# Attention heads issued in pairs on TensorE: scores of two heads, then transposes of two heads two pairs behind

## The chip, the cores and the metric

One Trainium2 chip, one of its cores. The metric is device time in microseconds (us) of one execution; the median of several runs is compared. Instructions of the engines are called PE (TensorE matmuls), PEld (its weight loads), DVE (VectorE), ACT (ScalarE), POOL (GpSimd) and SP (SyncE, which issues the DMAs).

## The reference, cut to what matters

One transformer block on x[8, 256, 128] in float32: an attention layer with 16 heads of width 8 and a bias by relative position, then a feed-forward layer of 8 experts of which each token takes two.

```python
h = _layernorm(x) * (1 + ca) + sa
Q, K, V = proj(Wq, bq), proj(Wk, bk), proj(Wv, bv)        # 16 heads of width 8
scores = einsum('bhqd,bhkd->bhqk', Q, K) / sqrt(8) + rel_bias_matrix
attn = softmax(scores, axis=-1)
out = einsum('bhqk,bhkd->bhqd', attn, V)
x = x + ga * (out @ Wo.T + bo)
h = _layernorm(x) * (1 + cb) + sb
# per expert: h @ W1.T, silu, @ W2.T, added where the token's top two hold the expert
x = x + gb * ffn(h)
```

## The kernel before

Every engine has its own program; semaphores tie them together. The order of the work on each engine is written out by hand: `batches(engine, head_step)` calls `head_step(b, h, own, prev, nxt)` for the 16 heads h of each of the 8 batches b (batches 1 to 6 in a hardware loop). At step h an engine does head h of batch b (`own`), the tail of batch b-1 (`prev`) and the front of batch b+1 (`nxt`), all at fixed places in h. After them `CLOSING` steps empty the pipeline, and further steps lie between the first products of the expert layer (`expert_step`, 32 steps per group of 512 tokens, 4 groups).

The life of one head:

- PE, scores: 2 matmuls (L1093, 32 partitions of `stack`, 256 columns) into `score_bank[h % 2]`. Head h uses strip h % 4 of 32 rows of the array.
- DVE, z = scores + bias and its maximum (L666, 2 instructions), into a ring of 4 slots.
- POOL, w = maximum - z (L444, 2 instructions), into a ring of 4 slots.
- PE, 4 transposes of w (L1000) into `turned_bank`, three heads behind the scores.
- ACT, probs = exp(-turned) (L897, one instruction), into a ring of 8.
- PE, once for four heads, values: 8 matmuls `v_wide` x `probs` (L1118, each 32 columns wide, four strips of columns) into `pv_bank`. A float32 matmul leaves two records in the trace, so these are 16 records.
- per eight heads: ACT copies the result to `o_sb` (L904), PE turns it (L1000), DVE divides by the sums (L677, L683), which makes `attn`.

Around this, once in a batch: PE makes Q and K (L1013) and V (L1135), spreads Q and K into `stack` (L1028, 4 x 2 matmuls), turns `normed`, `attn` and `gated_t` (L1000), and applies Wo (L1149). ACT evacuates these (`qk` L852, `qk_parts` L863, `stack` L869, `attn_t` L927, `gated_t` L934) and prepares one expert's weights per batch (`squares` L911 and L915, `w_hi` L920 and L922). ACT does them in program order between the exponentials: `squares` in steps 5 and 6 (two each) and 7, `w_hi` in 7 and 12, `qk_parts` in step 10.

What holds PE back in its order: scores of head n wait for z of head n-2 (`s_z`), transposes wait for w (`s_w_sub`) and for the exponential of the head two before (`s_p`), values wait for the exponential of the fourth head of their quad (`s_p`).

Of the kernel before, what the change touches and what calls it, by code (L numbers as in the profile page):

```python
# [13 lines left out]
P = 128  # L14
# [29 lines left out]
def adaln_block_kernel(nc, x, w_in_out, columns, rel_ext, gate_v, gate_g, gate_b, w1_v, w1_in_hid, w2_v,  # L44
# [7 lines left out]
    HT = 4  # L52
# [17 lines left out]
    with ExitStack() as ctx:  # L70
# [7 lines left out]
        score_bank, turned_bank = bank[0:2], bank[2:4]  # L78
        pv_bank, ot_bank, front_bank, tail_bank = bank[4:8]
# [39 lines left out]
        w = sb("w", [P, ZR, QT, S])  # L119
# [56 lines left out]
        normed2 = sb("normed2", [P, GT, D])  # L176
# [115 lines left out]
        CLOSING = 3  # L292

        def batches(engine, head_step):
# [10 lines left out]
            for h in range(CLOSING):  # L305
                head_step(B, h, False, True, False)

# [87 lines left out]
        def _(pool):  # L395
# [38 lines left out]
            def head_step(b, h, own, prev, nxt):  # L434
# [4 lines left out]
                ready, turned = counted(pool, n + 1), counted(pool, n - ZR + 1)  # L439
# [3 lines left out]
                for qt in range(QT):  # L443
                    sub = pool.tensor_scalar(w[:, h % ZR, qt, :], z[:, h % ZR, qt, :], -1.0,  # L444
                                             z_max[:, h % ZR, qt:qt + 1], ALU.mult, ALU.add)
# [42 lines left out]
        def _(dve):  # L488
# [165 lines left out]
            def head_step(b, h, own, prev, nxt):  # L654
                n = b * H + h
                if own:
# [6 lines left out]
                    for qt in range(QT):  # L663
# [3 lines left out]
                            z[:, h % ZR, qt, :], score_bank[h % 2][:, qt * S:(qt + 1) * S],  # L667
# [4 lines left out]
                if (prev and h == 6) or (own and h == 14):  # L672
                    pair = b * PAIRS + (h - 6) // 8 - 1
                    m = PAIRS - 1 if h == 6 else 0
                    turned = ot_bank[:, 0:S].rearrange("p (t j c) -> p t j c", t=QT, j=HT)
# [3 lines left out]
                    if h == 14:  # L679
                        at_least(dve, s_aT_ps, b)  # L680
# [43 lines left out]
                if nxt and h == 7:  # L724
# [34 lines left out]
                if own and not nxt:  # L759
# [5 lines left out]
                    if h == 6:  # L765
# [4 lines left out]
                    if h == 10:  # L770

                        dve.wait_ge(s_sq, B * (HC + 1))
# [71 lines left out]
        def _(act):  # L844
# [42 lines left out]
            def head_step(b, h, own, prev, nxt):  # L887
                if own and h < QUADS - 2:
                    evacuate_stack(b, h + 1)
                if (own and h >= 3) or (prev and h < 3):  # L890
                    n = b * H + h - 3
                    slot = (h - 3) % PR

                    act.wait_ge(s_t, n + 1)
                    if slot % HT == 0:
                        at_least(act, s_pv, b * QUADS + (h - 3) // HT - 1)
                    act.activation(probs[:, slot, :, :],  # L897
                                   turned_bank[(h - 3) % 2][:, :].rearrange("p (k q) -> p k q", k=QT),
                                   ACT.Exp, scale=-1.0).then_inc(s_p, 1)
                if (prev and h == 3) or (own and h == 11):  # L900
                    pair = b * PAIRS + (h - 3) // 8 - 1
                    act.wait_ge(s_pv, 2 * (pair + 1))
                    at_least(act, s_oT, pair)
# [365 lines left out]
```

## Time and profile before

| | us |
|---|---|
| median of 3 runs | 414.91 (411.15 to 415.88) |
| profiled execution, span of its instructions | 411.7 |
| attention, from the first scores to the last transposes | about 13 to 214 |
| one batch in the hardware loop | 24.4 |
| expert layer | about 214 to 411 |

The profiled execution's own time is its span, 411.7 us; nothing outside it is recorded. The time of a batch is the distance between the same instruction in two following batches. The granted clock is that of TensorE as a share of 2.4 GHz.

### The profile page before, as it was taken

What the parts mean: (1) busy time and instruction counts of PE and PEld (TensorE: products, weight loads), DVE (VectorE), ACT (ScalarE), POOL (GpSimd) and SP (SyncE); (2) the same over time, 40 slices, a digit from 0 to 9 for tenths busy, and PEclk for the clock granted to TensorE, in tenths of its full rate; (3) what the DMA queues carried; (4) which work ended last, traced back from release to release, by engine and by line L of the source; (5) the groups of instructions that cost most, each with busy time, mean ns of one, the idle gap of its engine ahead of it and who ended that gap; (6) DMA issues with size and microseconds to landing.
All of it is one profiled execution on the core that took longest, in us unless ns stands there. A gap on an engine that the chain in (4) does not pass through costs nothing.

```text
span 411.7 us, 9018 instructions
## 1 busy us (share of the span) xinstructions
PE 400.0 (97%) x2401; PEld 297.0 (72%) x2401; DVE 330.7 (80%) x1117; ACT 306.8 (75%) x557; POOL 191.9 (47%) x330
## 2 busy tenths in 40 slices
PE   8799999999999999999999999999999999999993
PEld 7566666766766766766667878787878878788882
DVE  4747778787887877877976798889898988988884
ACT  2347586776858677685768978898889878888883
POOL 5546677677767768676850122122212221221224
PEclk9758999999999999999999999999999999999998
DMA  8910111101111110111004000320002200131000
GB/s 243 336 53 1 54 53 51 51 14 37 51 51 51 51 41 10 51 51 53 0 2 175 33 0 2 103 103 27 0 1 104 102 25 0 37 144 53 0 0 26
DMA packets 18919, 23.07 MB, mean 56 GB/s; under 512 B 1192, under 2 KB 15536, under 8 KB 17872
## 3 DMA queue, kind: packets, MB, share of 16 engines
q1 hardware_dynamic: 18896, 22.80, 17.0%
q8 instruction: 10, 0.16, 0.2%
q14 instruction: 13, 0.11, 0.1%
HBM read 21.68 MB, written 1.11 MB: 55 GB/s over the span
## 4 chain that ended last, share of the span: by engine, by line
PE 93%; DVE 3%; ACT 2%; issue 1%; POOL 0%; POOLq 0%; DVEq 0%; ACTq 0%
PE bank L1000 24%; PE bank L1196 20%; PE bank L1184 20%; PE bank L1093 14%; PE bank L1118 8%; PE bank L1028 2%; PE bank L1013 2%; DVE normed L593 1%; PE bank L1135 1%; PE bank L1149 1%; PE bank L1070 1%; DVE h_lo L790 0%; DVE h_hi_rest L785 0%; DVE band L815 0%; DVE qk_parts L526 0%
## 5 line engine op out<-in xcount | busy, mean ns | idle before, releaser
L444 POOL TENSOR_SCALAR w<-z,z_max 128x256 f32<-128x256 f32 x256 | 128.7, 514 | 62.2 <-issue 52.6
L666 DVE CUSTOM_DVE_ANT_0 z<-bank,band 128x256 f32<-128x256 f32 x256 | 98.1, 420 | 43.0 <-issue 33.4
L963 ACT ACTIVATE z<-bank,cols,w_scale 128x512 f32<-128x512 f32 x128 | 99.3, 777 | 21.5 <-PE bank L1184 21.1
L897 ACT ACTIVATE probs<-bank 128x512 f32<-128x512 f32 x128 | 76.3, 597 | 50.7 <-PE bank L1000 49.1
L1000 PE MATMUL bank<-ident,w 128*128 128x128 f32 x512 | 86.9, 294 | 0.3 <-ACT probs L897 0.3
L482 POOL TENSOR_TENSOR band<-band 128x512 f32<-128x512 f32 x24 | 32.7, 1364 | 107.8 <-DVE band L815 107.8
L1000 PEld LDWEIGHTS bank<-ident,w 128*128 128x128 f32 x512 | 55.7, 144 | 18.4 <-issue 1.7
L1093 PE MATMUL bank<-stack 32*128 32x256 f32 x256 | 65.7, 336 | 0.8 <-ACT stack L869 0.5
L1093 PEld LDWEIGHTS bank<-stack 32*128 32x128 f32 x256 | 38.9, 189 | 28.3 <-issue 18.6
L790 DVE TENSOR_TENSOR h_lo<-z,qk_parts 128x512 fp32r<-128x512 f32 x64 | 43.7, 690 | 18.0 <-ACT qk_parts L970 17.2
L790 DVE TENSOR_TENSOR h_lo<-z,h_hi_rest 128x512 fp32r<-128x512 f32 x64 | 55.8, 906 | 2.2 <-ACT h_hi_rest L970 1.5
L1184 PE MATMUL bank<-stack,w_hi 128*128 128x512 f32 (+1 forms) x128 | 51.7, 404 | 0.1
L1184 PE MATMUL bank<-x_lo,w_hi 128*128 128x512 f32 (+1 forms) x128 | 50.5, 394 | 0.0
L1184 PE MATMUL bank<-stack,w_lo 128*128 128x512 f32 (+1 forms) x128 | 50.2, 393 | 0.0
L1196 PE MATMUL bank<-h_lo,w_hi 128*128 128x512 f32 x128 | 50.2, 392 | 0.0
L1118 PE MATMUL bank<-probs,v_wide 128*32 128x256 f32 x512 | 35.1, 393 | 0.0
L1184 PEld LDWEIGHTS bank<-stack,w_hi 128*128 128x128 f32 x128 | 24.0, 188 | 5.8 <-ACT z L963 0.7
L1184 PEld LDWEIGHTS bank<-stack,w_lo 128*128 128x128 f32 x128 | 24.0, 187 | 5.6
L1196 PEld LDWEIGHTS bank<-h_lo,w_hi 128*128 128x128 f32 x128 | 24.0, 188 | 5.2
L1184 PEld LDWEIGHTS bank<-x_lo,w_hi 128*128 128x128 f32 x128 | 24.1, 188 | 4.9
L1196 PE MATMUL bank<-h_hi_rest,w_hi 128*128 128x512 f32 x64 | 25.5, 399 | 0.7 <-DVE h_lo L790 0.7
L978 ACT ACTIVATE band<-bank,cols,w_scale 128x512 f32<-128x512 f32 (+1 forms) x33 | 24.9, 757 | 1.7 <-PE bank L1196 1.7
(134 smaller groups left out, 598.2 us busy)
## 6 DMA issues: line engine op xcount, KB each, us to landing
probs<-mask_rows SPq DMA_DIRECT2D x8, 1024.0 KB, 4.7
w_raw<-in_w_v_dram SPq DMA_DIRECT2D x16, 256.0 KB, 2.9
band<-in_rel_ext_dram SPq DMA_DIRECT2D x4, 768.0 KB, 8.2
w_t<-in_w_in_hid_dram SPq DMA_DIRECT2D x8, 256.0 KB, 2.7
w_t<-in_w_hid_out_dram SPq DMA_DIRECT2D x8, 256.0 KB, 3.1
x_sb<-in_x_dram SPq DMA_DIRECT2D x1, 896.0 KB, 6.5
out_dram<-x_sb SPq DMA_DIRECT2D x3, 256.0 KB, 2.3
wmod_sb<-in_wmod_dram SPq DMA_DIRECT2D x1, 384.0 KB, 3.6
```

The lines of the kernel that those rows point to most:

```text
L444: sub = pool.tensor_scalar(w[:, h % ZR, qt, :], z[:, h % ZR, qt, :], -1.0, z_max[:, h % ZR, qt:qt + 1], ALU.mult, ALU.add)
L482: pool.tensor_tensor(summed, summed, masked[:, e % 2, :], ALU.add).then_inc(s_sum, 1)
L666: last = dve.tensor_tensor_reduce(z[:, h % ZR, qt, :], score_bank[h % 2][:, qt * S:(qt + 1) * S], band[:, h, last_key:last_key + S][:, ::- ...
L790: dve.tensor_tensor(h_lo[:, t % HR, :], hidden[:, t % HR, :], h_hi[t % HR].bitcast(F32), ALU.subtract).then_inc(s_hlo, 1)
L897: act.activation(probs[:, slot, :, :], turned_bank[(h - 3) % 2][:, :].rearrange("p (k q) -> p k q", k=QT), ACT.Exp, scale=-1.0).then_inc(s ...
L963: act.activation(hidden[:, t % HR, :], bank[t % 2][:, :], ACT.Silu, bias=cols[:, C_B1 + t:C_B1 + t + 1], scale=w_scale[:, e, t % HC:t % HC ...
L978: act.activation(y_out[:, e % 2, part], bank[2 + e % 2][:, part], ACT.Identity, bias=cols[:, C_B2 + e:C_B2 + e + 1], scale=w_scale[:, e, H ...
L1000: return pe.transpose(dst, src, ident[0:n, 0:n])
L1093: last = pe.matmul(score_bank[h % 2][:, qt * S:(qt + 1) * S], part[:, 0, qt * P:(qt + 1) * P], part[:, 1, :], start=True, stop=True)
L1118: last = pe.matmul(pv_bank[32 * j:32 * (j + 1), 0:S], v_wide[:, kt, HT * g + j, :], probs[:, (HT * g + j) % PR, kt, :], start=(g % 2 == 0 ...
L1184: last = pe.matmul(bank[t % 2][:, :], weights[:, e, part], tokens[:, bass.ds(g, 1), :], start=(i == 0), stop=(i == 2))
L1196: last = pe.matmul(bank[2 + e % 2][:, :], weights[:, e, k, :], part, start=(k == 0 and i == 0), stop=(k == HC - 1 and i == 2))
```

## The change

It has these parts.

1. PE goes by pairs (`pairs`, `pair_step`): scores of heads 2p and 2p+1, 4 matmuls (`score_pair`); then, in four of the eight pairs, the values of a quad (`weigh_values`); then the 8 transposes of heads 2p-4 and 2p-3 (`turn_pair`); then the rest of both steps (`rest_of_head`). `CLOSING` goes from 3 to 4.
2. Three score banks in place of two; `pv_bank` and `ot_bank` become the halves of one bank, so values of a new octet also wait for `attn` (`s_at`).
3. The ring of w has 8 slots in place of 4. The space comes from `normed2`, which now lies in `squares`.
4. The steps of the other engines move by one head where they depend on this: ACT's exponentials (4 behind), `o_sb` (steps 4 and 12, ahead of the exponential), `attn_t` (9), `gated_t` (11); DVE's division (7 and 15) and `h_t` (6); on PE V stands behind the transposes of pair 1, `normed` in step 5, `make_stack` of the next batch in steps 13 and 15.

```diff
-        score_bank, turned_bank = bank[0:2], bank[2:4]
-        pv_bank, ot_bank, front_bank, tail_bank = bank[4:8]
+        score_bank, turned_bank = (bank[0], bank[1], bank[4]), bank[2:4]
+        pv_bank, ot_bank = bank[5][:, 0:S], bank[5][:, S:2 * S]
+        front_bank, tail_bank = bank[6:8]
...
+        WR = 8
+        w = sb("w", [P, WR, QT, S])
...
-        normed2 = sb("normed2", [P, GT, D])
+        normed2 = squares[:, :].rearrange("p (t d) -> p t d", t=GT)
...
+            def score_pair(b, p):
+
+                n, g = b * H + 2 * p, p // 2
...
+                at_least(pe, s_z, n if p == 0 else n - 1)
+                for h in (2 * p, 2 * p + 1):
+                    part = stack[32 * (h % HT):32 * (h % HT + 1), g, :, :]
                     for qt in range(QT):
-                        last = pe.matmul(score_bank[h % 2][:, qt * S:(qt + 1) * S],
+                        last = pe.matmul(score_bank[h % SB][:, qt * S:(qt + 1) * S],
                                          part[:, 0, qt * P:(qt + 1) * P], part[:, 1, :], start=True, stop=True)
                     last.then_inc(s_score, 1)
...
+            def turn_pair(b, p):
+
+                for h in (2 * p, 2 * p + 1):
+                    m = b * H + h - CLOSING
+                    slot = (h - CLOSING) % WR
                     pe.wait_ge(s_w_sub, m + 1)
                     at_least(pe, s_p, m - 1)
...
+            def pair_step(b, p, own, prev, nxt):
+
+                if own:
+                    score_pair(b, p)
+                if (prev and p in (0, 2)) or (own and p in (4, 6)):
+                    weigh_values(b, p)
+                if (own and p >= 2) or (prev and p < 2):
+                    turn_pair(b, p)
+                for h in (2 * p, 2 * p + 1):
+                    rest_of_head(b, h, own, prev, nxt)
...
-                if nxt and h >= H - 2:
-                    make_stack(b + 1, h - (H - 2))
+                if nxt and h in (13, 15):
+                    make_stack(b + 1, (h - 13) // 2)
...
-            batches(pe, head_step)
+            pairs(pe, pair_step)
```

PE in the middle of a batch, before (heads 6 to 8; `bank0` and `bank1` are scores, `bank2` and `bank3` turned w, `bank4` values):

```order
L1093 MATMUL bank0<-stack 128x256 [waits z_ready]
L1000 MATMUL bank3<-ident,w 128x128 [waits probs_ready,w_ready]
L1000 MATMUL bank6<-ident,normed 128x128 [waits v_ready,normed_ready]
L1093 MATMUL bank1<-stack 128x256 [waits z_ready]
L1000 MATMUL bank2<-ident,w 128x128 [waits probs_ready,w_ready]
L1118 MATMUL bank4<-probs,v_wide 32x256 [waits v_ready,o_evacuated,probs_ready]
L1118 MATMUL bank4<-probs,v_wide 32x256 x7
```

And now (pair 3, which is heads 6 and 7, and the start of pair 4; `bank5` holds values and their turned copy):

```order
L1107 MATMUL bank0<-stack 128x256 [waits z_ready]
L1107 MATMUL bank0<-stack 128x256
L1107 MATMUL bank1<-stack 128x256 x2
L1015 MATMUL bank2<-ident,w 128x128 [waits probs_ready,w_ready]
L1015 MATMUL bank2<-ident,w 128x128 x3
L1015 MATMUL bank3<-ident,w 128x128 [waits probs_ready,w_ready]
L1015 MATMUL bank5<-ident,o_sb 128x128 [waits attn_ready,o_evacuated]
L1107 MATMUL bank4<-stack 128x256 [waits z_ready]
L1107 MATMUL bank0<-stack 128x256 x2
L1136 MATMUL bank5<-probs,v_wide 32x256 [waits attn_ready,v_ready,o_evacuated,probs_ready]
```

Four scores and eight transposes stand together where two and four alternated, and the values, which followed the transposes of a later head, now stand one group of scores behind the transposes of the last head that they need.

ACT in steps 5 to 11, now:

```order
L926 ACTIVATE squares,norm_sq<-w_raw 128x128 x2
L917 ACTIVATE probs<-bank 128x512
L930 ACTIVATE squares,norm_sq<-w_raw 128x512
L935 ACTIVATE w_hi<-w_t 128x512
L942 ACTIVATE attn_t<-bank,cols 128x256
L867 ACTIVATE qk<-bank,bq_scaled 128x256
L869 ACTIVATE qk<-bank,cols 128x256
L878 ACTIVATE qk_parts<-qk 64x512 x2
L949 ACTIVATE gated_t<-bank,ga_col 128x256
```

The order of its other work is that of before, but each exponential between them is that of a head one earlier.

## Rows read from the trace of the kernel before

**Rows 1.** The page: span, busy time by engine, the chain that ended last by engine.

```profile
span 411.7 us, 9018 instructions
PE 400.0 (97%) x2401; PEld 297.0 (72%) x2401; DVE 330.7 (80%) x1117; ACT 306.8 (75%) x557; POOL 191.9 (47%) x330
PE 93%; DVE 3%; ACT 2%; issue 1%; POOL 0%; POOLq 0%; DVEq 0%; ACTq 0%
```

**Rows 2.** Busy time of each engine in one batch and at the start; PEclk is the granted clock.

```profile
93.30:117.70 24.40, 24.40 (x190) 16.70 (x188) 19.41 (x91) 17.58 (x40) 17.92 (x35) 1.00 0.15 43
...
20.00:24.00 4.00, 4.00 (x16) 2.89 (x15) 2.36 (x13) 2.24 (x7) 2.29 (x6) 0.50 0.02 5
```

**Rows 3.** Waits in that batch, the only kind of PE over 1 us: total, times, longest.

```profile
PEld bank L1093 <- issue: 2.3, 10, 0.4
```

**Rows 4.** Timeline of PE in that batch: start, length, instruction, count.

```profile
98.05 0.49 PE L1093 MATMUL bank<-stack 32*128 32x256 f32 x2
98.27 0.27 PE L1093 MATMUL bank<-stack 32*128 32x256 f32 x1
98.48 0.66 PE L1000 MATMUL bank<-ident,w 128*128 128x128 f32 x4
98.97 0.38 PE L1000 MATMUL bank<-ident,o_sb 128*128 128x128 f32 x2
99.28 0.50 PE L1093 MATMUL bank<-stack 32*128 32x256 f32 x2
```

**Rows 5.** Timeline of PE: values, Wo, and matmuls of the same kind in a row.

```profile
101.53 1.07 PE L1118 MATMUL bank<-probs,v_wide 128*32 128x256 f32 x16
102.53 0.50 PE L1093 MATMUL bank<-stack 32*128 32x256 f32 x2
106.56 0.60 PE L1149 MATMUL bank<-attn_t,w_t 128*128 128x256 f32 x2
107.09 0.50 PE L1093 MATMUL bank<-stack 32*128 32x256 f32 x2
...
12.50 0.40 PE L1028 MATMUL bank<-qk_parts,sel 128*128 128x256 f32 x2
12.62 0.28 PE L1028 MATMUL bank<-qk_parts,sel 128*128 128x256 f32 x1
```

**Rows 6.** Groups in that batch by line: count, busy us, mean ns of one.

```profile
L666 DVE CUSTOM_DVE_ANT_0 z<-bank,band 128x256 f32<-128x256 f32 x33 | 12.7, 421 | 4.8 <-issue 3.7 <-POOL w L444 0.8
...
L1118 PE MATMUL bank<-probs,v_wide 128*32 128x256 f32 x64 | 4.3, 385 | 0.0
```

**Rows 7.** Timeline of ACT, and the one place where PE waited for an exponential.

```profile
99.17 0.60 ACT L897 ACTIVATE probs<-bank 128x512 f32<-128x512 f32 x1 [0.41 <-PE bank L1000]
99.66 0.30 ACT L911 ACTIVATE squares<-w_raw 128x128 f32<-128x128 f32 x1
99.95 0.30 ACT L911 ACTIVATE squares<-w_raw 128x128 f32<-128x128 f32 x1
107.80 1.27 ACT L863 ACTIVATE qk_parts<-qk 64x512 fp32r<-64x512 f32 x2
109.10 0.60 ACT L897 ACTIVATE probs<-bank 128x512 f32<-128x512 f32 x1
...
213.05 1.08 ACT L897 ACTIVATE probs<-bank 128x512 f32<-128x512 f32 x2 [0.99 <-PE bank L1000]
213.79 0.63 PE L1000 MATMUL bank<-ident,w 128*128 128x128 f32 x4 [0.34 <-ACT probs L897]
```

**Rows 8.** Timeline of PE at the start, at the lower clock.

```profile
15.91 0.50 PE L1093 MATMUL bank<-stack 32*128 32x256 f32 x2 [0.35 <-DVE z_max L666]
18.24 0.79 PE L1093 MATMUL bank<-stack 32*128 32x256 f32 x2
18.96 1.11 PE L1000 MATMUL bank<-ident,w 128*128 128x128 f32 x4
20.00 0.79 PE L1093 MATMUL bank<-stack 32*128 32x256 f32 x2
```

More of the change, by code:

```diff
@@ L306, in batches, with pairs @@
                 head_step(B, h, False, True, False)
+        def pairs(engine, pair_step):
+            for p in range(HP):
+                pair_step(0, p, True, False, True)
+            with engine.Fori(1, B - 1) as b:
+                for p in range(HP):
+                    pair_step(b, p, True, True, True)
+            for p in range(HP):
+                pair_step(B - 1, p, True, True, False)
+            for p in range(CLOSING // 2):
+                pair_step(B, p, False, True, False)
         N1 = E * HC
@@ L670, in head_step @@
                     last.then_inc(s_z, 1)
[L672 to L675, printed above, removed]
+                if (prev and h == 7) or (own and h == 15):
+                    pair = b * PAIRS + (h - 7) // 8 - 1
+                    m = PAIRS - 1 if h == 7 else 0
+                    turned = ot_bank[:, :].rearrange("p (t j c) -> p t j c", t=QT, j=HT)
                     dve.wait_ge(s_oT, pair + 1)
@@ L944, in head_step @@
                         front_hi(0)
-                if not own and h == 2:
+                if not own and h == 3:
                     act.activation(silu_first[:, :], cols[:, 0:1], ACT.Silu)
@@ L1123, in head_step, with weigh_values @@
-                if (prev and h == 5) or (own and h == 13):
-                    pair = b * PAIRS + (h - 5) // 8 - 1
+            def weigh_values(b, p):
+                quad, octet = b * QUADS + (p - 4) // 2, b * PAIRS + (p - 4) // 4
+                g = ((p - 4) // 2) % QUADS
+                pe.wait_ge(s_p, HT * (quad + 1))
+                if g % 2 == 0:
+                    at_least(pe, s_o, octet)
+                    at_least(pe, s_at, octet)
+                if g == 0:
+                    pe.wait_ge(s_v, b + 1)
+                for kt in range(QT):
+                    for j in range(HT):
+                        last = pe.matmul(pv_bank[32 * j:32 * (j + 1), :], v_wide[:, kt, HT * g + j, :],
+                                         probs[:, (HT * g + j) % PR, kt, :],
+                                         start=(g % 2 == 0 and kt == 0),
+                                         stop=(g % 2 == 1 and kt == QT - 1), skip_group_check=True)
+                last.then_inc(s_pv, 1)
```

93 lines of the change are left out of this document (36 added, 57 removed).

## The prediction

> **What bounds the kernel now.** I read the page's head first: PE is busy 97% of the span and 93% of the chain that ended last is PE's [rows 1]. The table of busy time by stretch then says how the other engines stand in one batch of the attention loop, 24.4 us long: PE 24.4, DVE 19.4, ACT 17.6, POOL 17.9 [rows 2]. The waits of that batch hold no wait of a PE matmul; what PE shows most is weight loads before which it waited for nothing, 2.3 us in total [rows 3]. So PE's own issue order is the clock of the attention phase, and every 0.1 us per head that PE saves is 0.1 us of the kernel until another engine is late. The expert layer, from 214 us on, is not touched.
>
> The timeline of PE shows what a head costs. The second score matmul starts 0.22 after the first (98.05 to 98.27), the first transpose 0.21 after that (98.48), the four transposes take 0.49 until the next transpose of the same kind may start (98.97), and from the second `o_sb` transpose (98.97 + 0.11 = 99.08) to the next scores 0.20 pass (99.28) [rows 4]. A transpose within a row costs 0.11: 0.38 for two, less the 0.27 of the last. Of 0.49 the first gap is then 0.49 - 3 x 0.11 = 0.16. A head is 0.22 + 0.21 + 0.49 + (0.20 - 0.11) = 1.01. The change of kind costs twice per head: about 0.09 each way over the plain spacing, and the first matmul of each kind also shows its weight load (0.22 against 0.12, 0.16 against 0.11). The 0.12 is the spacing of matmuls with as many columns and weights that stay in one kind (12.50 to 12.62) [rows 5].
>
> **Part 1, pairs.** Two heads were 2.02. A pair is: second score 0.22, third x, fourth 0.12, change 0.20, eight transposes 0.49 + 4 x 0.11 = 0.93, change 0.09; together 1.56 + x. The unknown is x, from the second score of one head to the first of the next, since no row has two score groups of different strips in a row without a wait between. Its bounds: 0.22, if each starts like the second after the first [rows 4]; about 0.01, if two strips of the array work side by side. The values show the latter for strips of columns: 64 records of 385 ns are 24.6 us of matmul in 4.3 us of PE [rows 6]. The middle is 0.12, the spacing in one kind [rows 5]. I take 0.01, because the scores of neighbouring heads lie in different strips and different banks, as the values do in different strips; it saves 2.02 - 1.57 = 0.45 per pair, 3.6 per batch. With 0.12 it is 2.8, with 0.22 it is 1.9.
>
> The Trainium skill, "TensorEngine Tiling (Array Packing)", Key Properties, says that a change of tiling mode drains the array and that different tiles load and multiply in parallel. The trace agrees with the first (0.09 per change); it bears out the second for strips of columns only. By "TensorE: Matmul & The Clock Gate", Part 3, matmuls in different row strips start about 4 ns apart, which by estimate is x near 0 too.
>
> **Part 2, what moves off the values.** V and one stack product stood right behind the values, with a change of kind of their own, and now stand behind transposes. Each drops a change (0.09) and a visible weight load (0.05 to 0.1): 0.3 per batch. The values themselves stay at 1.00 (101.53 to 102.53) [rows 5] and still have a change on both sides. Nothing else on PE is added: the same matmuls, in another order. PE without waits: 24.4 - 3.6 - 0.3 = 20.5 per batch.
>
> **Part 3, what PE then waits for.** The values of a quad need the exponential of its last head. Before, the scores and transposes of a further head lay between that head's transposes and the values; now it is one group of scores (0.55), and ACT has other work ahead of that exponential. From the first transpose of a head to its exponential it is 0.69 (98.48 to 99.17), from one exponential to ACT's next 0.49 (99.17 to 99.66), each `squares` 0.29, each `qk_parts` 0.65 (107.80 to 109.10 for two), and from the start of an exponential to the PE instruction that waited for it 0.74 (213.05 to 213.79) [rows 4, 7]. Three places follow.
> - Pair 3 to pair 4: ACT does exp(2), two `squares`, exp(3). From transposes of head 2 to values: 0.69 + 0.49 + 0.58 + 0.74 = 2.50. PE meanwhile has 0.93 of transposes, 0.31 for `o_sb` with the change, 0.55 of scores: 1.79. Wait 0.7. These values also wait for `attn` of DVE, whose step 7 ends about then; that may add 0.1.
> - Pair 5 to pair 6: exp(6), both `qk_parts`, exp(7): 0.69 + 0.49 + 1.30 + 0.74 = 3.22, against 0.93 + 0.53 (Wo to the scores, 106.56 to 107.09 [rows 5]) + 0.55 = 2.01. Wait 1.2.
> - Pair 7 to the next batch: ACT copies stack 0 behind exp(10): 0.69 + 0.49 + 0.74 = 1.92 until PE's first scores may go, against 0.93 + 0.22 for `o_sb` + about 0.3 for a stack product: 1.5. Wait 0.4.
> In pairs 0 and 2 the exponentials have nothing between them, and a V or a batch's edge lies ahead: no wait. Together 2.4 per batch. A batch becomes 20.5 + 2.4 = 22.9, which is 1.5 less; DVE's 19.4 still fits, at 85%. The wait of scores for z (now heads n-1, and at pair 0 the last z of the batch before) is met when DVE has done one more head, two instructions of 0.42 [rows 6]; laying DVE's steps beside PE's pairs I find it met some tenths of a microsecond ahead each time. The order of SP's and POOL's queues does not change, and w is ready two pairs ahead. `normed2` in `squares` matters once, in step 8 of the last batch, when `squares` are done.
>
> **Part 4, the ends.** Batch 0 runs at the granted clock 0.50, 1.2 GHz [rows 2], after a stretch with gaps on PE (0.35 at 15.91 among them); a head there is 1.76 (18.24 to 20.00) [rows 8]. Its pairs save up to 0.7 at that clock and 0.45 later, some 4 in all; but the first transposes now come after six scores, not four, and scores 4 wait for DVE's third z, 1.4 of idle PE near 15 to 17; and a wait or so as above. Net 2.2. The last batch has no `qk_parts`, `stack` or `normed` of a next one, so only the first wait (0.8) stays; DVE has the expert layer's front in it, for which I add 0.5: 3.7 - 1.3 = 2.4. The close is longer: one more head to turn (0.4), one more values group (1.0), and two exponentials in a row that nothing hides (0.6): it costs 2.1.
>
> **Sum.** 2.2 + 6 x 1.5 + 2.4 - 2.1 = 11.5; I take 11.2, as a wait of 0.1 to DVE's `attn` is likely in half the batches. The profiled execution is 411.7, so 400.5 after. The median of the runs shown is 414.91, 3.2 above; the same saving on it (2.7%) gives **403.7 us**. The runs shown spread by over 4 us, and about 1% (4 us) is what a measurement of this kernel can tell from no change.
>
> **Rivals.**
> - The strips do not overlap: x is 0.12 or 0.22. The pairs lose 0.8 or 1.7 per batch, of which the three waits give back a third, because shorter scores cover less there. Per batch 0.5 to 1.1 less: 408 to 411. For it: the only row of the same shape has 0.12. Against: the values' records.
> - The strips overlap wholly: scores of the second head also start beside the first matmul of the first head, 0.44 per group for 0.55. Five of eight pairs keep it, 0.55 per batch: 399. For it: the values' 16 records run four by four. Against: PE would have to put the third matmul ahead of the second.
> - More waits than the three. DVE is at 85%, its steps are uneven (most lie in pairs 1, 3 and 7, where PE's are the shortest, as no values stand there), and PE now gives and asks for two heads at once. Against: the ring of z and the three banks take two heads. One more wait of 0.5 to 1 per batch gives 408 to 411. It takes 3.9 us of waits per batch, 1.5 above my sum, until nothing is gained.
> - Slower: the clock. PE has not been idle in the loop; now it idles 10% of a batch in gaps of up to 1.2 us, and the start has a longer gap. After gaps at the start the granted clock was 0.50 until about 33 us [rows 2, 8]. At that level a pair costs by these rows some 2.8, not 1.57: 10 us per batch. From about one more batch at 1.2 GHz on, the kernel is slower than before; one or two give 416 to 424. Against it: PE stays at work nine tenths of each batch.
> - The change does not do what it says: PE waits for z or w in each pair, since scores of two heads are needed at once, and the time is that of before, 413 to 416. Against: w is made two pairs ahead.
>
> The skill's "TensorE: Matmul & The Clock Gate", Part 1, says the throttled state is the default and that activity lifts it; with that the start of this trace agrees (0.50 after the gaps), and the fourth rival rests on the rows alone.
>
> **How the numbers follow.** Forecast (401 to 406) 0.42, no overlap 0.20, whole overlap 0.10, more waits 0.15, clock 0.08, no effect 0.05. Faster by over 1% is below 410.8: 0.42 + 0.10 + 0.17 + 0.10 = 0.79. Slower by over 1%: 0.09, the clock and a little. Within: 0.12. The range 398 to 412.5 leaves out the clock, the no-effect case and a little at the low end.
>
> **What would show it.** Right: batches 22.9 apart; a score group of four with 0.01 between its second and third; about 0.7, 1.2 and 0.4 of PE waiting, twice ahead of values for `probs` and once ahead of scores for `stack`; ACT busy near 77% of a batch. Wrong: x of 0.12 or more; a wait for `z_max` or `w` in each batch; a granted clock below 1.00 beyond 35 us; or a close after the last scores that takes over 5 us.

## The result, and the profile after

| | before | after |
|---|---|---|
| median | 413.4 us (4 runs, 411.15 to 415.88) | 402.87 us (4 runs, 402.22 to 403.46) |
| span of the profiled execution | 411.7 | 401.7 |
| one batch of the loop | 24.40 | 22.93 |

The ratio is 0.9734, with a 95% interval of 0.9684 to 0.9783: 2.7% faster. The forecast was 403.7. An execution's time turned out to lie about 1.8 us above its span (403.46 beside 401.7), in both kernels, so that cancels.

The head of the page after answers to [rows 1]: span, busy time by engine, and from further down the group of the values.

```profile
span 401.7 us, 9031 instructions
PE 367.5 (92%) x2401; PEld 281.6 (70%) x2401; DVE 329.2 (82%) x1117; ACT 301.0 (75%) x557; POOL 196.9 (49%) x330
...
L1136 PE MATMUL bank<-probs,v_wide 128*32 128x256 f32 x512 | 36.0, 399 | 18.2 <-ACT probs L917 9.5
```

PE has 32 us less of busy time, but the span is only 10 us shorter: PE is now idle for 34 us of it, where it was for 12. Over half of the 34, 18.2 us, stands ahead of the values, a group that waited for nothing in the batch of [rows 6].

Busy time by stretch after, with the columns of [rows 2]: one batch, the low clock at the start, and three stretches in which it is high, low and high again.

```profile
86.60:109.50 22.90, 20.03 (x188) 14.56 (x188) 19.10 (x91) 16.72 (x40) 18.68 (x35) 1.00 0.15 46
...
20.00:24.00 4.00, 3.40 (x17) 2.42 (x15) 2.95 (x17) 2.00 (x7) 3.07 (x8) 0.50 0.00 1
...
32.00:34.00 2.00, 0.91 (x8) 0.49 (x6) 1.94 (x9) 1.95 (x4) 1.55 (x3) 1.00 0.01 4
...
36.00:38.00 2.00, 2.00 (x13) 1.71 (x10) 0.49 (x4) 0.94 (x2) 1.29 (x3) 0.52 0.00 0
38.00:40.00 2.00, 2.00 (x19) 1.61 (x17) 1.04 (x7) 1.71 (x5) 0.11 (x1) 1.00 0.00 0
```

The batch is 22.9 long and PE is busy in 20.0 of it. No engine is full: DVE is at 83%, ACT at 73%. The granted clock is 0.50 (1.2 GHz) from 14.0 to 31.1 us, 1.00 (2.4 GHz) up to 34.5, then 0.50 once more up to 37.9, and 1.00 from there until PE's work is done. Ahead of the second low stretch PE stood idle for 1.50 us, in batch 0, before values that waited for an exponential:

```profile
34.44 1.92 PE L1136 MATMUL bank<-probs,v_wide 128*32 128x256 f32 x16 [1.50 <-ACT probs L917]
```

The kernel before had one such stretch while PE worked, from 16.4 to 33.4 us, and no second one.

The two long waits of PE's matmuls in the batch from 86.6 to 109.5, which answer to [rows 3] (total, times, longest):

```profile
PE bank L1136 <- DVE attn L699: 1.2, 1, 1.2
PE bank L1136 <- ACT probs L917: 1.2, 1, 1.2
```

PE's timeline after, which answers to [rows 4, 5]. The second row lies in a narrow view of the third's group, its last two records.

```profile
94.31 0.41 PE L1015 MATMUL bank<-ident,normed 128*128 128x128 f32 x2 [0.20 <-DVE v_wide L738]
94.87 0.28 PE L1107 MATMUL bank<-stack 32*128 32x256 f32 x2
94.65 0.50 PE L1107 MATMUL bank<-stack 32*128 32x256 f32 x4
95.08 1.09 PE L1015 MATMUL bank<-ident,w 128*128 128x128 f32 x8
96.01 0.38 PE L1015 MATMUL bank<-ident,o_sb 128*128 128x128 f32 x2
96.33 0.50 PE L1107 MATMUL bank<-stack 32*128 32x256 f32 x4
98.01 1.07 PE L1136 MATMUL bank<-probs,v_wide 128*32 128x256 f32 x16 [1.18 <-DVE attn L699]
...
103.01 0.50 PE L1107 MATMUL bank<-stack 32*128 32x256 f32 x4
104.68 1.07 PE L1136 MATMUL bank<-probs,v_wide 128*32 128x256 f32 x16 [1.17 <-ACT probs L917]
...
109.51 0.50 PE L1107 MATMUL bank<-stack 32*128 32x256 f32 x4 [0.23 <-ACT stack L884]
```

A group of four scores lasts 0.50 to its end, as long as a group of two did, and the next transposes start 0.43 after it (94.65 to 95.08). The four records start at 94.65, 94.66, 94.87 and 94.88: the first matmuls of both heads start together, and 0.22 later both second ones, which are the ones that raise a semaphore at the end of a head. The eight transposes take 0.93 to the first `o_sb` (95.08 to 96.01), as forecast. Then PE stands twice ahead of values: from 96.33 + 0.43 = 96.76 to 98.01 and from 103.44 to 104.68.

Where the 10.0 us of the span came from, by the first scores of batch 1 and of batch 7 (42.07 and 188.46 before, 40.68 and 178.23 after) and the first product of the expert layer (214.17 before, 203.04 after):

| stretch | saved | forecast |
|---|---|---|
| up to batch 1 | 1.4 | 2.2 |
| six batches | 8.8 | 9.0 |
| last batch and close | 0.9 | 0.3 |
| expert layer | -1.0 | 0 |

Of the 1.0 lost in the expert layer 0.72 is one wait, of the transpose of `attn` for the division, which now comes late behind the close:

```profile
210.63 0.44 PE L1015 MATMUL bank<-ident,attn 128*128 128x128 f32 x2 [0.72 <-DVE attn L699]
```

### The profile page after: what moved, and what is told of

Read it like the earlier page. It is cut to its first block, busy times and chain, and to the rows that moved or that the text cites. A ratio compares the mean times of both kernels' runs of the same rounds, so it can differ in the third digit from the quotient of the medians.

```text
span 401.7 us, 9031 instructions
## 1 busy us (share of the span) xinstructions
PE 367.5 (92%) x2401; PEld 281.6 (70%) x2401; DVE 329.2 (82%) x1117; ACT 301.0 (75%) x557; POOL 196.9 (49%) x330
## 4 chain that ended last, share of the span: by engine, by line
PE 49%; DVE 4%; ACT 3%; issue 1%; POOL 0%; POOLq 0%; ACTq 0%; DVEq 0%
PE bank L1228 21%; PE bank L1216 20%; PE bank L1015 4%; PE bank L1136 2%; DVE squares L609 1%; ACT probs L917 1%; PE bank L1107 1%; DVE h_lo L805 1%; PE bank L1085 1%; DVE z L682 1%; DVE h_hi_rest L800 1%; DVE band L830 0%; ACT z L978 0%; ACT L962 0%; ACT squares L926 0%
## 5 line engine op out<-in xcount | busy, mean ns | idle before, releaser
L460 POOL TENSOR_SCALAR w<-z,z_max 128x256 f32<-128x256 f32 x256 | 133.7, 535 | 44.6 <-issue 32.3
L682 DVE CUSTOM_DVE_ANT_0 z<-bank,band 128x256 f32<-128x256 f32 x256 | 95.7, 418 | 29.2 <-issue 22.6
L917 ACT ACTIVATE probs<-bank 128x512 f32<-128x512 f32 x128 | 72.9, 595 | 39.9 <-PE bank L1015 38.7
L1015 PE MATMUL bank<-ident,w 128*128 128x128 f32 x512 | 74.3, 289 | 0.3 <-ACT probs L917 0.3
L1015 PEld LDWEIGHTS bank<-ident,w 128*128 128x128 f32 x512 | 57.5, 146 | 19.7 <-issue 14.3
L805 DVE TENSOR_TENSOR h_lo<-z,qk_parts 128x512 fp32r<-128x512 f32 x64 | 43.7, 691 | 19.2 <-ACT qk_parts L985 18.2
L1136 PE MATMUL bank<-probs,v_wide 128*32 128x256 f32 x512 | 36.0, 399 | 18.2 <-ACT probs L917 9.5
L1107 PE MATMUL bank<-stack 32*128 32x256 f32 x256 | 33.8, 340 | 2.2 <-ACT stack L884 1.8
L1136 PEld LDWEIGHTS bank<-probs,v_wide 128*32 128x32 f32 x512 | 14.9, 111 | 29.4 <-ACT probs L917 21.4
L1107 PEld LDWEIGHTS bank<-stack 32*128 32x128 f32 x256 | 20.3, 193 | 15.3 <-issue 8.2
L1228 PE MATMUL bank<-h_hi_rest,w_hi 128*128 128x512 f32 x64 | 25.6, 399 | 0.7 <-DVE h_lo L805 0.7
```

Source lines behind the costliest of these rows:

```text
L460: sub = pool.tensor_scalar(w[:, h % WR, qt, :], z[:, h % ZR, qt, :], -1.0, z_max[:, h % ZR, qt:qt + 1], ALU.mult, ALU.add)
L682: last = dve.tensor_tensor_reduce(z[:, h % ZR, qt, :], score_bank[h % SB][:, qt * S:(qt + 1) * S], band[:, h, last_key:last_key + S][:, :: ...
L805: dve.tensor_tensor(h_lo[:, t % HR, :], hidden[:, t % HR, :], h_hi[t % HR].bitcast(F32), ALU.subtract).then_inc(s_hlo, 1)
L917: act.activation(probs[:, slot, :, :], turned_bank[h % 2][:, :].rearrange("p (k q) -> p k q", k=QT), ACT.Exp, scale=-1.0).then_inc(s_p, 1)
L1015: return pe.transpose(dst, src, ident[0:n, 0:n])
L1107: last = pe.matmul(score_bank[h % SB][:, qt * S:(qt + 1) * S], part[:, 0, qt * P:(qt + 1) * P], part[:, 1, :], start=True, stop=True)
```

## The experiments

All twelve start from the changed kernel. "Batch" is the distance of PE's Wo product between two batches of the profile. Ratios are to the kernel before, run again on the same chip: e1 to e4 ran on one chip, e5 to e11 on a second, e12 on a third.

| kernel | median us | ratio (95%) | batch us |
|---|---|---|---|
| changed kernel | 402.87 | 0.9734 (0.9684 to 0.9783) | 22.93 |
| e1 alternate | 427.63 | 1.0293 (1.0209 to 1.0376) | 25.60 |
| e2 interleaved | 403.27 | 0.9723 (0.9682 to 0.9765) | 22.93 |
| e3 two banks | 408.71 | 0.9869 (0.9827 to 0.9910) | 23.51 |
| e4 ring 4 | 401.92 | 0.9688 (0.9646 to 0.9731) | 22.93 |
| e5 division first | 397.75 | 0.9623 (0.9581 to 0.9665) | 22.49 |
| e6 parts later | 401.22 | 0.9692 (0.9665 to 0.9720) | 22.86 |
| e7 w2 early | 402.74 | 0.9715 (0.9669 to 0.9761) | 22.95 |
| e8 all three | 399.22 | 0.9639 (0.9603 to 0.9674) | 22.4 to 22.7 |
| e9 both splits | 399.53 | 0.9757 (0.9631 to 0.9883) | 22.50 |
| e10 normed turned later | 392.16 | 0.9586 (0.9462 to 0.9711) | 22.00 |
| e11 squares later | 406.14 | 0.9885 (0.9828 to 0.9942) | 23.12 |
| e12 one part between | 389.27 | 0.9429 (0.9370 to 0.9489) | 21.19 |

Totals of kernels whose batches are nearly as long differ by 1 to 2 us (e4 and e6 beside the changed kernel). The low clock at the start ends at different times, and a difference of this size in the total alone says nothing; the batch does. The kernel before itself ran between 407.2 and 416.6 us beside e5 to e12: in its runs of 407 to 408 us the mean granted clock was 0.991 to 0.994, in those of 411 to 414 us 0.974 to 0.981. With that spread the verdict of e9 to e12 against it, by totals alone, is unclear, and e3 is within 2% of it; their batches are what the text goes by.

### What the parts of the change carry

**e1: every other part kept, but heads alternate again.**

```diff
-                if own:
-                    score_pair(b, p)
-                if (prev and p in (0, 2)) or (own and p in (4, 6)):
-                    weigh_values(b, p)
-                if (own and p >= 2) or (prev and p < 2):
-                    turn_pair(b, p)
+                for i in range(2):
+                    if own:
+                        score_pair(b, p, (i,))
+                    if i == 0 and ((prev and p in (0, 2)) or (own and p in (4, 6))):
+                        weigh_values(b, p)
+                    if (own and p >= 2) or (prev and p < 2):
+                        turn_pair(b, p, (i,))
```

> The changed kernel with its three score banks, eight slots of w, four heads of lag and moved steps, but on TensorE scores and transposes alternate again head by head: scores 2p, values, transposes 2p-4, scores 2p+1, transposes 2p-3. Theory (the gain is TensorE's order: fewer changes of kind, and score matmuls of two strips side by side): TensorE without waits goes back to about 24.2 us per batch, most of the waits vanish under it, and the time is 412 to 416 us, that of before. Rival (the gain is the looser coupling by the third bank, the ring and the lag): it stays within 3 us of the 402.9 of the changed kernel.

Slower than the kernel before, by 2.9%, and above both ranges expected: PE's own work rose as the theory had it (24.2 expected, 24.0 found below), but the waits did not vanish. PE's timeline shows the waits ahead of the values:

```profile
91.92 1.07 PE L1137 MATMUL bank<-probs,v_wide 128*32 128x256 f32 x16 [0.59 <-ACT probs L917]
...
110.29 1.07 PE L1137 MATMUL bank<-probs,v_wide 128*32 128x256 f32 x16 [0.61 <-DVE attn L699]
...
117.53 0.42 PE L1137 MATMUL bank<-probs,v_wide 128*32 128x256 f32 x4 [0.59 <-ACT probs L917]
```

The batch is 25.6 (91.92 to 117.53). The distances ahead of its four groups of values, less the 0.43 of the scores, add to some 1.6 of waiting, so PE's own work is 24.0, close to the 24.4 of before. The rest of the change (banks, ring, lag of four, values right behind the scores) thus takes 0.4 off PE's work, about the 0.3 of part 2, and costs 1.6 of waits. The pairs take another 24.0 - 19.6 = 4.4 off PE's work and add 1.7 of waits, net 2.7 per batch.

What the grouping saves can be read from the rows. Two heads with nothing else between took 2 x (0.43 + 0.49 + 0.09) = 2.02; a pair takes 0.43 of scores, 0.93 of transposes and 0.09 for the change, 1.45. Of the 0.57 saved, 0.43 is the second head's scores, 0.09 a change of kind and 0.05 the transposes; eight pairs make 4.6 of it, near the 4.4. Within one strip the second matmul still starts 0.22 after the first, so four in one strip would by estimate take the 0.87 that two groups took: about three quarters of what pairs save would then be the two strips at work side by side, and one quarter the fewer changes of kind. No run keeps the pairs and takes the overlap away.

Of the 26.9 us between the two spans (428.6 and 401.7) 5.0 are there at the first scores of batch 1 (45.68 against 40.68), 16.7 are added up to those of batch 7, and 5.2 in the last batch and the close. Those 5.0 go with a longer stretch of low clock:

```profile
44.00:48.00 4.00, 4.00 (x27) 2.64 (x27) 3.14 (x14) 1.44 (x3) 1.49 (x5) 0.56 0.02 6
```

In this kernel the granted clock is 0.50 up to 47.5 us; after the change it is 1.00 from 38. It was 0.50 again in the close, from 225.0 to 228.4, which is part of the 5.2. What makes it rise sooner or later wasn't tried by itself.

**e2: the two heads' scores interleaved in the order of issue.**

```diff
-                for h in (2 * p, 2 * p + 1):
-                    part = stack[...]
-                    for qt in range(QT):
+                for qt in range(QT):
+                    for h in (2 * p, 2 * p + 1):
+                        part = stack[...]
```

> The four score matmuls of a pair are issued strip by strip in turn (head 2p first half, head 2p+1 first half, then the second halves) in place of both halves of one head and then of the other. Theory (the chip already starts the first matmuls of both strips together, as the starts 94.65, 94.66, 94.87, 94.88 in the changed kernel say): the same four starts, 0.43 us from the first score to the first transpose, time within 1 us of 402.9. Rival (those starts are an artefact of the records, the queue is in order and one more overlap is to be had): the group gets shorter by 0.1 us, and 0 to 5 us come off the time.

No difference, 22.93 per batch in both. Strip A, A, B, B and A, B, A, B take the same time, as the four start times above say: the chip puts the second strip's first matmul beside the first strip's, whichever way they are issued.

**e3: two score banks.**

```diff
-        score_bank, turned_bank = (bank[0], bank[1], bank[4]), bank[2:4]
+        score_bank, turned_bank = bank[0:2], bank[2:4]
...
-                at_least(pe, s_z, n if p == 0 else n - 1)
+                at_least(pe, s_z, n)
```

> Pairs as in the changed kernel but with two score banks, so that scores of a pair wait for z of both heads of the pair before. Theory: in the short pairs (1, 3, 5, 7), where TensorE needs 1.7 to 2.0 us and VectorE's two z and its other steps take 2.3 to 3.0, scores now wait for the second z; 0.5 to 1.5 us per batch, 406 to 413 us. Rival (the values' waits for ScalarE and VectorE absorb that): within 1.5 us of 402.9.

```profile
97.03 0.51 PE L1107 MATMUL bank<-stack 32*128 32x256 f32 x4 [0.86 <-DVE z_max L682]
97.79 1.07 PE L1136 MATMUL bank<-probs,v_wide 128*32 128x256 f32 x16 [0.25 <-DVE attn L699]
```

With two banks scores wait for z, as expected (0.86 ahead of the group at 97.03, the longest of three such waits in the batch), and the values behind them wait 0.25 where it was 1.18: a wait moved ahead takes its length from the one behind it. The net price of two banks is 0.6 per batch.

**e4: the ring of w with 4 slots.**

```diff
-        WR = 8
+        WR = 4
```

> Pairs as in the changed kernel but with four slots of w in place of eight, so that w of a head waits until the head four before is transposed, which is in the same pair step. Theory: GpSimd runs out of the time it has ahead and starts w only after the transposes of the same step; with 1.0 us per head for two heads and the z ring behind it, VectorE and then TensorE wait in most pairs: 0.5 to 1.5 us per pair, 420 to 450 us. Rival (the lead of w over its transposes is never used): within 1.5 us of 402.9.

```profile
POOL w L460 <- PE bank L1015: 4.2, 4, 1.6
```

The theory that VectorE and then PE would wait in most pairs, with 420 us or more, fell; the rival held. POOL does wait 4.2 per batch for slots, but it has that much to spare, and PE's waits and the batch (22.93) are those of the changed kernel. The eight slots and the move of `normed2` are worth nothing here, once the pairs are there.

### What sets the waits that are left

**e5: the wait at pair 4, DVE or ACT.** ACT's exponential ended in time in the changed kernel. These are ACT's and DVE's timelines ahead of the values at 98.01:

```profile
96.86 0.58 ACT L917 ACTIVATE probs<-bank 128x512 f32<-128x512 f32 x1
```

```profile
95.97 0.54 DVE L535 TENSOR_SCALAR h_t<-bank,mod 128x256 f32<-128x256 f32 x1
...
97.11 0.26 DVE L693 RECIPROCAL recip<-bank 128x16 f32<-128x16 f32 x1
97.40 0.36 DVE L699 TENSOR_TENSOR attn<-bank,recip 128x64 f32<-128x64 f32 x2
```

By the forecast's 0.74 from an exponential's start, PE could go at 97.60; it went at 98.01, behind the second `attn`. `h_t` (0.54) stands ahead of the division on DVE, and e5 puts it behind:

```diff
-                if nxt and h == 6:
+                if nxt and h == 7:
                     make_h_t(b + 1)
```

> On VectorE h_t goes from step 6 to step 7, behind the division that makes attn; nothing else changes. Theory (the values of pair 4 wait for attn, and h_t of 0.54 us stands ahead of it): attn is ready 0.45 to 0.54 us earlier, then the exponential of head 3 is last, which allows 0.4 us: the wait ahead of these values falls from 1.25 us (scores end to values) to about 0.8, and 7 batches give 2 to 3 us: about 400.0. Rival (my forecast's reading: ScalarE's squares set this wait): within 1 us of 402.9.

```profile
92.58 0.51 PE L1107 MATMUL bank<-stack 32*128 32x256 f32 x4
93.81 1.07 PE L1136 MATMUL bank<-probs,v_wide 128*32 128x256 f32 x16 [0.73 <-ACT probs L917]
```

The wait goes from 1.25 to 0.80 (92.58 + 0.43 to 93.81) and its releaser from DVE to ACT; the batch is 0.44 shorter, 2.6 in six, as the theory had it. The total moved by 5.1: most of the rest is there before batch 1 begins (first scores at 37.82 for 40.68), and the granted clock was 1.00 from 29.4 us on, with no second low stretch.

**e6: `qk_parts` behind exp(7).** ACT's timeline of the changed kernel shows what stands ahead of the awaited exponential at pair 6:

```profile
102.74 1.27 ACT L878 ACTIVATE qk_parts<-qk 64x512 fp32r<-64x512 f32 x2
104.03 0.60 ACT L917 ACTIVATE probs<-bank 128x512 f32<-128x512 f32 x1
```

```diff
-                if nxt and h == 10:
+                if nxt and h == 11:
                     split_hi(b + 1)
```

> On ScalarE both qk_parts of the next batch go from step 10 to step 11, behind the exponential of head 7 in place of ahead of it. Theory (the values of pair 6 wait for that exponential, and the two qk_parts of 0.65 us each stand ahead of it): the wait of 1.2 us ahead of them falls to about 0; VectorE's split then ends later and the stack product behind it waits up to 0.5 us; net 0.7 us in each of 6 batches: about 398.7. Rival (the wait only moves to the stack product and to z): within 1 us of 402.9.

```profile
99.10 0.50 PE L1107 MATMUL bank<-stack 32*128 32x256 f32 x4
99.53 1.07 PE L1136 MATMUL bank<-probs,v_wide 128*32 128x256 f32 x16
...
102.74 0.50 PE L1043 MATMUL bank<-qk_parts,sel 128*128 128x256 f32 x2 [0.89 <-DVE qk_parts L542]
```

The wait ahead of the values is gone wholly (99.10 + 0.43 = 99.53), so `qk_parts` was its cause. But the stack product waits 0.89 three microseconds later, since its second half needs DVE's residue of the later `qk_parts`. Of 1.24 a gain of 0.07 per batch stayed, so the rival was right. In batch 0 the wait of 1.50 ahead of the values became 0.21, and here the clock did not fall a second time.

**e7: a part of `w_hi` and `w_lo` moved to other steps**, as a control: work of the same size that no wait of PE hangs on.

```diff
-                if own and h == 12:
+                if own and h == 7:
                     act.activation(w2_hi[...], w2_t[...], ACT.Copy)
...
-                if own and h == 15:
+                if own and h == 9:
                     e = bass.ds(b, 1)
```

> w_hi of the second expert matrix goes on ScalarE from step 12 to step 7 and its w_lo on VectorE from step 15 to step 9, where both engines idle over 1 us in the changed kernel. Theory (what costs is which instruction stands ahead of the awaited one, not how busy an engine is; neither of these stands ahead of one that TensorE waits for): within 1 us of 402.9. Rival (VectorE at 83% and its collisions with GpSimd set the pace): the waits for z and attn shrink, 399 to 401.

22.95: no effect. Work moved to where it stands ahead of no awaited instruction changed nothing, though the `w_lo` that moved is longer than the `h_t` of e5, which gave 0.44.

**e8** is e5, e6 and e7 together.

```diff
-                if nxt and h == 6:
+                if nxt and h == 7:
                     make_h_t(b + 1)
...
-                if own and h == 15:
+                if own and h == 9:
                     e = bass.ds(b, 1)
...
-                if own and h == 12:
+                if own and h == 7:
                     act.activation(w2_hi[...], w2_t[...], ACT.Copy)
...
-                if nxt and h == 10:
+                if nxt and h == 11:
                     split_hi(b + 1)
```

> The three moves of e5, e6 and e7 together. Theory: they act at different places and add: 402.9 - 2.9 - 4.2 = 395.8, between 394.5 and 397.5. Rival (VectorE, needed 19 of 22 us, then holds TensorE elsewhere): 397.5 to 401.

The gains do not add: expected were 394.5 to 397.5, and it is no better than e5 alone (399.22 and 397.75). Its batches are not even: 22.4 in three of five distances, 22.7 in two.

**e9: e5 and e6, and DVE does both halves of its split in step 11**, to be done sooner for the stack product.

```diff
-                if nxt and h in (11, 12):
-                    split_lo(b + 1, h - 11)
+                if nxt and h == 11:
+                    for i in range(2):
+                        split_lo(b + 1, i)
```

> e5 and e6 together, and on VectorE both splits of the next batch's Q and K stand in step 11, ahead of z of head 12, in place of one in step 11 and one in 12. Theory (in e6 the wait only moved, from the values of pair 6 to the stack product, because z of head 12 stood ahead of the second split): both waits go, a batch falls from the 22.5 us of e5 to 21.3 to 21.8, and the time from 397.8 to about 392. Rival (VectorE is then late for z of heads 12 to 15 instead): 22.3 us per batch, above 396.

Below are PE's timeline, then DVE's.

```profile
103.25 0.50 PE L1108 MATMUL bank<-stack 32*128 32x256 f32 x4 [0.31 <-DVE z_max L682]
...
106.06 0.50 PE L1108 MATMUL bank<-stack 32*128 32x256 f32 x4 [0.81 <-DVE z_max L682]
```

```profile
100.97 1.41 DVE L542 TENSOR_TENSOR qk_parts<-qk,qk_parts 64x512 fp32r<-64x512 f32 x2 [0.81 <-ACT qk_parts L879]
```

Expected was at most 21.8, measured 22.50, which is the rival's. DVE waits 0.81 for ACT and then works 1.41 on the splits with a z behind them, so the scores now wait for z twice, 1.1 together. That is the wait of e6 in a third place.

**e10: e9 with `normed` turned one pair later**, behind DVE's copy of V, on which the transpose at 94.31 waited in the changed kernel.

```diff
-                if nxt and h == 5:
+                if nxt and h == 7:
```

> e9, and on TensorE normed of the next batch is turned in step 7, behind o_sb, in place of step 5, where it waits 0.37 us for VectorE's copy of V. Theory: that wait goes, about 0.35 us per batch comes off, 2 us in all against e9, as the exponential and the division that pair 4 waits for move up with it. Rival (these waits are one chain on VectorE, and what goes at pair 2 comes back ahead of the values of pair 4): within 0.5 us of e9.

```profile
87.96 0.38 PE L1016 MATMUL bank<-ident,normed 128*128 128x128 f32 x2
...
89.32 1.07 PE L1137 MATMUL bank<-probs,v_wide 128*32 128x256 f32 x16 [0.54 <-ACT probs L918]
...
100.79 0.50 PE L1108 MATMUL bank<-stack 32*128 32x256 f32 x4 [0.81 <-DVE z_max L682]
```

22.00, half a microsecond less, where 0.35 was expected. The total fell by 7.4 where 2 were expected; 4.3 of the 6.8 between the profiled spans are there at the first Wo product (49.82 for 54.07), with a clock of 1.00 from 25.2 us for 31.0. The transpose waits for nothing, and it stands as useful work where PE otherwise idled ahead of the values. The wait of 0.81 for z is that of e9.

**e11: e10 with all `squares` two steps later** on ACT, to free exp(3).

```diff
-                if own and h in (5, 6):
+                if own and h in (7, 8):
...
-                if own and h == 7:
+                if own and h == 8:
```

(POOL's step that uses their sums goes from 8 to 10.)

> e10, and on ScalarE the squares of steps 5 to 7 go to steps 7 and 8, behind the exponential of head 3 (GpSimd's power from step 8 to 10 with them). Theory (both the exponential of head 3 and attn hold the values of pair 4, within 0.1 us of each other): 0.0 to 0.2 us per batch, so within 1.5 us of e10, since the division stays. Rival (the forecast's reading that the squares set this wait alone): 0.5 us per batch, 3 to 4 us off.

```profile
95.47 1.07 PE L1137 MATMUL bank<-probs,v_wide 128*32 128x256 f32 x16 [0.52 <-DVE attn L699]
...
101.69 1.07 PE L1137 MATMUL bank<-probs,v_wide 128*32 128x256 f32 x16 [0.48 <-ACT probs L918]
104.44 0.50 PE L1044 MATMUL bank<-qk_parts,sel 128*128 128x256 f32 x2 [0.44 <-DVE qk_parts L542]
```

Neither theory had it: 14 us slower than e10, with a batch of 23.12 for 22.00. The moved work stands ahead of later exponentials and of `qk`, and the waits come back at three places. The last batch is 26.5 long, where it is 21.8 in e10. There `normed2`, which lies in `squares`, can only be made when `squares` are done; PE waits 2.61 for it, and then the granted clock is 0.50 from 191.7 to 198.5:

```profile
192.23 1.09 PE L1016 MATMUL bank<-ident,squares 128*128 128x128 f32 x4 [2.61 <-DVE squares L609]
```

```profile
191.80:198.40 6.60, 6.17 (x34) 4.31 (x38) 5.10 (x22) 2.28 (x4) 4.24 (x7) 0.50 0.00 0
```

How the 1.12 per batch divides among these was not taken apart.

**e12: one half of the split ahead of exp(7), one behind it.** e5, the later transpose of `normed`, and:

```diff
-                if nxt and h == 10:
-                    split_hi(b + 1)
+                if nxt and h in (10, 11):
+                    split_hi(b + 1, (h - 10,))
```

DVE's halves stay in steps 11 and 12.

> From the changed kernel: on VectorE h_t behind the division (step 7, as e5), on TensorE normed turned in step 7 (as e10), and on ScalarE only one qk_parts ahead of the exponential of head 7, the other behind it; VectorE's splits stay in steps 11 and 12. Theory (each awaited instruction has its own few tenths in front of it, and z of head 12 is not held up when one part comes early): the wait ahead of the values of pair 6 falls from 1.17 to about 0.6 us, no new wait for z, a batch takes 21.4 to 21.6 us against 22.0 in e10, and the time is 388 to 390. Rival (VectorE gives z late again, as in e9 and e10): 22.0 us per batch, 391 to 394.

```profile
89.23 1.07 PE L1137 MATMUL bank<-probs,v_wide 128*32 128x256 f32 x16 [0.53 <-ACT probs L918]
...
94.23 0.50 PE L1108 MATMUL bank<-stack 32*128 32x256 f32 x4
95.11 1.07 PE L1137 MATMUL bank<-probs,v_wide 128*32 128x256 f32 x16 [0.38 <-ACT probs L918]
...
110.42 1.07 PE L1137 MATMUL bank<-probs,v_wide 128*32 128x256 f32 x16 [0.54 <-ACT probs L918]
```

```profile
89.20:110.40 21.20, 20.01 (x188) 14.51 (x188) 18.94 (x91) 16.54 (x40) 18.58 (x35) 1.00 0.18 49
```

21.19 per batch (89.23 to 110.42), a little below the 21.4 expected, and 389.27 us, in the expected range: 5.7% less than before by the ratio, and the best kernel here. It differs from e10 in two things, the half of ACT's split ahead of exp(7) and DVE's halves back in two steps, which were not tried one by one. PE is busy in 20.0 of 21.2, as many microseconds as in the changed kernel. The waits ahead of the values are 0.60 and 0.45 where they were 1.25 and 1.24, and no score waits for z. Of the 14.6 us between the two profiled spans (401.7 and 387.1) the six batches are 6 x 1.74 = 10.4; most of the rest, 4.3, had been won when batch 1 began.

## Why the prediction came out right

The predicted 403.7 lies 0.8 from the measured 402.9. The outline held: PE's order was the clock of the loop, pairs shorten it, and waits take back part. Two terms were mis-sized and cancelled, and that is luck; so is a part of the last step, as the saving forecast (11.2) was larger than that of the spans (10.0) and was taken from a median of 414.91, which came out as 413.4 with one more run.

**Part 1, the step that failed: x = 0.01 with a fourth matmul of 0.12 behind it, a score group of 0.55.** The strips overlap wholly and the group takes 0.43. That is the mechanism of the second rival (0.44), with a chance of 0.10; against it stood the argument that PE would have to put the third matmul ahead of the second. It does: 94.65, 94.66, 94.87, 94.88, and e2 shows that the order of issue makes no difference. 0.12 in eight pairs is 1.0 per batch too much in the sum. The 0.12 itself came from matmuls of 128 rows [rows 5], where scores use 32; in either strip the second matmul still started 0.22 after the first. (The 2.8 that the prediction gives for x = 0.12 is 2.7 by its own terms.) By the Trainium skill, "TensorE: Matmul & The Clock Gate", Part 3, weight loads for other row strips are pulled ahead, matmuls of different strips start about 4 ns apart, and matmuls start in the order of issue. The trace agrees with the second, with about 0.01 us between the first two, and not with the third: the second head's first matmul (94.66) started ahead of the first head's second (94.87).

**Part 2** held: PE's own work in a batch is 22.9 less 3.3 of waits = 19.6, which is the forecast's 20.5 less that 1.0, within 0.1. The transposes of a pair (0.93) are as computed.

**Part 3, the second step that failed: the waits add to 2.4.** They add to 3.3.
- Pair 3 to pair 4: 0.7 plus 0.1 forecast, 1.25 measured. Of the 0.45 missed, 0.12 is the shorter score group, which covers less. The cause was put on ACT's `squares`, but DVE's `attn` is what came last, and e5 shows it: with the division ahead of `h_t` the wait is 0.80 and ends with ACT's exponential, which fits the 0.7 forecast for that path with the 0.12 added.
- Pair 5 to pair 6: 1.2 forecast (1.33 with the shorter score group), 1.24 measured, behind both `qk_parts` as said; e6 takes them away and the wait with them.
- Pair 7 to the next batch: 0.4 forecast, 0.3 measured, with 0.17 more ahead of the values of pair 0, which had been given none.
- Not seen: 0.36 in pair 3, where the transpose of `normed` waits for DVE's `v_wide` (93.95 to 94.31). e10 moves that transpose behind `o_sb` and gains 0.5.

So PE's work was 0.9 to 1.0 too long in the sum and its waits 0.9 too short, and the batch of 22.9 came out as measured for reasons that only partly hold. The two are linked in part only: a shorter score group lengthens each wait behind it by as much (here two, 0.24), but most of the rest is DVE's, `attn` and `v_wide`.

**Part 4** was off by 0.8 at the start (1.4 for 2.2), by 0.6 the other way in the last batch and close, and missed 1.0 in the expert layer, which it had called untouched; the delayed `attn` transpose there is 0.72 of it, the rest stays open. At the start the idle time forecast for z near 15 to 17 us was 0.20; the long wait was the 1.50 ahead of the values at 34.44, with the second stretch of low clock behind it. e9, whose clock rose for good at 31.0, began batch 1 2.1 us sooner (38.55 for 40.68) with batches only 0.4 shorter, so by estimate that stretch cost about 1.7.

**The other rivals.** The rival of the clock came true in batch 0 and not in the loop: 0.50 from 34.5 to 37.9 us, after the gap of 1.50, and 1.00 behind that although PE idles 13% of each batch, in gaps of up to 1.25. The same gap with the same fall stands in e2, e4 and e7; in e6 and e9, where it is 0.21, the clock stayed up, but it did so in e5 too, with a gap of 1.51. So the gap goes with the fall in most of these runs and does not settle it alone. More waits than three: there is one more of 0.36 and one of 0.17, none for z or w. No effect: w is ready, even with four slots (e4).

**The signs it named.** Of those for right, the batch (22.93), the 0.01 between strips and the three places of waiting were there; ACT was busy 73% of a batch, not 77%. Of those for wrong, two were there: a granted clock below 1.00 beyond 35 us, and a close of over 5 us, if it is counted from the last scores (196.93) to the first expert product (203.04): 6.1, where it was 3.8.

## What to carry to other kernels

Where an engine alternates between two kinds of work, put as many of one kind together as banks allow, and neighbours of one kind into different strips of the array; here that was worth 2.7 us of a 25.6 us batch, by estimate three quarters of PE's saving through the strips, and the larger ring beside it nothing. Once the bounding engine has gaps, busy shares no longer say what to move: look at which single instruction stands ahead of the awaited one on the other engine, and mind that two engines may be late at the same place, of which the trace names only the last. In e6, e9 and e11 a block moved away whole took its wait along; in e10 and e12 work that waits for nothing went into the gap, or half of the block was moved, and the batch got shorter, though not all waits went. And when totals differ by a few microseconds, compare the period of the loop first: the clock at the start alone moved them by as much.

## What the runs showed of the hardware

Matmuls in two strips of rows start in step even when the second strip's are issued after both of the first: four matmuls of 0.22 spacing in 0.43.

A stretch of low clock can follow a gap of PE well after the start: 0.50 from 34.5 us behind a gap of 1.50 in the changed kernel, and from 191.7 behind a wait of 2.61 in e11. In e5 a gap of 1.51 was followed by none.

POOL's w takes longer while DVE makes `w_lo`, an instruction with two inputs. The two timelines, POOL's first:

```profile
98.60 1.48 POOL L460 TENSOR_SCALAR w<-z,z_max 128x256 f32<-128x256 f32 x2 [0.30 <-issue]
...
101.21 0.48 POOL L460 TENSOR_SCALAR w<-z,z_max 128x256 f32<-128x256 f32 x1
```

```profile
99.05 0.69 DVE L759 TENSOR_TENSOR w_lo<-w_t,w_hi 128x512 f32 x1
```

The two w from 98.60 on, of which the second lies beside the 0.69 of DVE, took 1.48, where twice the 0.48 of one is 0.96. The "GPSIMD Engine Reference" of the Trainium skill says in its table of specifications that the engine's SBUF interfaces are shared with VectorE, with contention when VectorE has two SBUF inputs; these rows agree, and no matmul of PE waited for w in this batch.
